# A transformer block with routed experts on one core: sums of the last stage by TensorE, routed rows sent earlier, one bias add moved

## Chip, cores and metric

One of the eight cores of a Trainium2 chip runs the whole kernel as one program. The metric is the device time of one execution in microseconds (us). The engines are TensorE (PE), VectorE (DVE), ScalarE (ACT), GpSimd (POOL) and SyncE (SP); each has its own instruction stream, and they meet on semaphores.

## What is computed

The reference, cut to what matters here (B = 4, T = 1024, D = 128, 16 heads, 8 experts of which 2 are taken for each row, float32):

```python
h = layernorm(x) * (1 + ca) + sa
x = x + ga * (attention(h) @ o_w.T + o_b)          # causal, low-rank q and k
h = layernorm(x) * (1 + cb) + sb
scores = sigmoid(h @ gate_w + bias)
top_scores, top_idx = top_k(scores, 2)              # then divided by their sum
combined = sum over the 2 experts of  w * 0.1 * (gelu(h @ up_w[e] + up_b[e]) @ down_w[e] + down_b[e])
shared   = 0.1 * (gelu(h @ sw_up + sb_up) @ sw_down + sb_down)
out = shared + combined
out = out / (max(abs(out), axis=-1) + 1e-6)
x = x + gb * out
```

The common factor 0.1 drops out in the division; the kernel leaves it out and adds 1e-5 to the maximum instead of 1e-6.

## The kernel before

**Tiling.** The 4096 rows are 32 tiles of 128 rows, or 8 chunks of four tiles (512 rows); one batch is two chunks. A chunk of [128, 4, 128] float32 fills one PSUM bank of 128 x 512. All inputs between the stages stay in SBUF: `x_sb` (residual), `y_all` (attention output, later `xn2`, the second layer norm, and later still `acc`, the output of the shared expert; the three are one buffer), `QK` (q and k parts, later the routed rows, `routed` and `fin`).

**Order of the work.** Everything is unrolled by hand. `plan()` writes one list of steps for a batch (row maxima, exponentials, products with v, and side work), and each engine's `body` walks through the same list and does its part of every step. A batch has four groups of four heads; a step `("exp", q, u, k)` is group q, unit u, k-th bank fill. The last batch carries the side work of the batch before it and the routing of the first three batches (24 tiles, `EARLY`).

**Around the end of attention.** POOL zeroes the upper triangle of each diagonal unit (L913). `SEND_AT` puts the sends of tiles 0 to 3 at four steps of the last group. A send (`dispatch_tile`, L873 to L886) is two indirect DMAs on POOL's queue, one for each of the two experts of a row: 128 rows of 130 float32 from the normalised rows to `routed_dram`, at the positions in `row_at`. `rows_sent` counts them. After the last batch POOL does, in this order (L942 to L951): two adds of the gated output bias to the last batch's `x_sb` (`fetch` with n = 1, L815), the iota `make_dest(2)`, then `rstd2(0)` and `rstd2(1)`, each one power for the second layer norm of a chunk of the last batch, each waiting for DVE's variance; then 56 sends, of tiles 4 to 31. Tiles 24 to 31 belong to the last batch and wait for `positions_done` 2 and for `make_dest(2)`.

Meanwhile PE, ACT and DVE finish the last batch: PE turns `y_all` and multiplies by the output weights (L1205, L1207), DVE adds the residual (L1521, waiting for `y_fetched`, which the bias adds raise), takes the variance (L1529 to L1538), and norms the two chunks (L1720 to L1728, behind `last_rstd`). PE then runs the shared expert for eight chunks (L1330, L1340, L1342), with the turns of the last batch (L1221), its logits and counts in between; DVE's `place(1)` ends with `positions_done` 2 (L1664).

**Slot stage.** The sent rows lie in regions by expert; 39 slots of 256 rows are worked off. SP waits for all sends (`rows_sent`, L732) and for the table of slots, reads the slot's place by a register (L737) and loads its rows (L741). PE turns them (L1376), ACT copies them, PE multiplies up (L1384), ACT does gelu (L1105), PE multiplies down (L1402), DVE scales with the routing weight (L1796), POOL sends the results to `result_dram` (L958).

**Last stage.** SP waits for all results, then loads for each of the eight chunks the results of both experts, [128, 4, 128] each, into `routed[:, 0]` and `routed[:, 1]` (L751, 16 loads), and stores each chunk of `fin` once `fin_done` allows (L755). Per chunk m, POOL adds the first result to `acc` (L971), DVE adds the second (L1812), takes the largest absolute value of each row (L1814), adds `tiny` (L1817, 128 x 4) and takes the reciprocal (L1821); POOL multiplies the sum by the gate into `fin` (L975); ACT scales tiles 2 and 3 by the reciprocal (L1124), DVE tiles 0 and 1 (L1825); DVE adds the residual (L1830). DVE's and POOL's loops run the second half of chunk m - 1 behind the first half of chunk m.

## Time and profile before

| what | value |
|---|---|
| runs | 914.65, 914.98, 910.97 us; median 914.65 |
| profiled execution | 911.14 us, its span 909.4 us |
| mean granted TensorE clock | 0.923 of full |
| PE busy | 782.3 us (86%) |
| DVE busy | 571.8 us (63%) |
| ACT busy | 476.5 us (52%) |
| POOL busy | 375.9 us (41%) |
| chain that ended last | PE 72%, DVE 7%, ACT 6%, DMA 5%, issue 4%, POOL 3% |

All times in the rows are us from the start of the span unless marked ns. A timeline row has its start, its length (merged where "xN" stands behind it), the engine, the line of the kernel, the operation, output and input, and in brackets how long the engine had been idle and what ended that. An f32 product of PE shows as two instructions. The granted clock of TensorE (PEclk) is a share of full speed: 1.00 is 2.4 GHz, 0.50 is 1.2 GHz.

### The profile page before, as it was taken

How to read it: one execution, taken by the hardware profiler on the slowest of the kernel's cores; microseconds unless marked ns; L12 is line 12 of the kernel's file. 1: busy time of each engine (PE TensorE's matmuls, PEld its weight loads, DVE VectorE, ACT ScalarE, POOL GpSimd, SP SyncE). 2: the span in 40 equal slices, each digit the busy share in tenths (PEclk: the TensorE clock that was granted, in tenths of full speed). 3: DMA queues.
4: the chain of work that ended last, by engine and by line, in shares of the span. 5: the costliest groups of instructions: out<-in, count | busy, mean ns of one | idle time of the engine just before them, and what ended most of it. 6: DMA issues, size and time to landing. Idle time of an engine off the chain costs nothing.

```text
span 909.4 us, 17808 instructions
## 1 busy us (share of the span) xinstructions
PE 782.3 (86%) x5402; PEld 463.2 (51%) x5402; DVE 571.8 (63%) x1259; ACT 476.5 (52%) x978; POOL 375.9 (41%) x504
## 2 busy tenths in 40 slices
PE   4639999999899997999999999987998699999800
PEld 4413444444344553344454555333776599999800
DVE  3259877777877795777797887872250144444357
ACT  0300666756766663666666665665453355555401
POOL 2200234221352444243354543254777255555553
PEclk9955799999999999799999999989999699999955
DMA  5161422453222543122453000042111122222172
GB/s 107 36 172 43 134 70 66 119 155 101 76 68 77 153 130 92 50 60 78 132 144 94 16 2 3 1 133 102 51 53 54 46 72 65 71 68 76 30 205 72
DMA packets 87410, 74.41 MB, mean 82 GB/s; under 512 B 10080, under 2 KB 81515, under 8 KB 84898
## 3 DMA queue, kind: packets, MB, share of 16 engines
q1 hardware_dynamic: 80386, 63.83, 25.3%
q0 software_dynamic: 4544, 8.47, 2.9%
q10 hardware_dynamic: 2400, 1.11, 0.7%
q8 instruction: 42, 0.69, 0.3%
q14 instruction: 38, 0.31, 0.1%
HBM read 36.88 MB, written 36.93 MB: 81 GB/s over the span
## 4 chain that ended last, share of the span: by engine, by line
PE 72%; DVE 7%; ACT 6%; DMA 5%; issue 4%; POOL 3%; SPq 1%; ACTq 1%; DVEq 0%; POOLq 0%
PE bank L1183 15%; PE bank L1292 14%; PE bank L1276 12%; PE bank L1384 8%; PE bank L1402 7%; ACT probs L1042 4%; PE bank L1187 3%; POOL routed_rows L884 3%; DMA QK<-qk_parts 2%; PE bank L1330 2%; PE bank L1158 2%; PE bank L1340 2%; PE bank L1302 2%; PE bank L1376 1%; DMA probs<-in_kb 1%
## 5 line engine op out<-in xcount | busy, mean ns | idle before, releaser
L1508 DVE TENSOR_REDUCE rowmax<-bank 128x1 f32<-128x512 f32 (+3 forms) x608 | 363.4, 656 | 111.9 <-PE bank L1187 67.8
L1042 ACT ACTIVATE probs<-bank 128x512 f32<-128x512 f32 (+1 forms) x608 | 301.0, 594 | 113.0 <-PE bank L1276 111.3
L1183 PE MATMUL bank<-QK 72*128 72x512 bf16 (+3 forms) x768 | 223.2, 350 | 19.1 <-DMA QK<-qk_parts 18.3
L1276 PE MATMUL bank<-QK 75*128 75x512 bf16 (+3 forms) x768 | 211.4, 338 | 18.8 <-ACT probs L1042 10.5
L1292 PE MATMUL bank<-probs,vg 128*32 128x512 f32 (+3 forms) x1536 | 149.8, 507 | 1.5 <-POOL probs L913 1.5
L913 POOL TENSOR_SCALAR_AFFINE_SELECT probs<-probs 128x512 f32<-128x512 f32 x128 | 82.3, 653 | 134.8 <-ACT probs L1042 124.9
L1183 PEld LDWEIGHTS bank<-QK 72*128 72x128 bf16 x768 | 69.0, 100 | 132.5 <-DVE rowmax L1508 55.7
L1276 PEld LDWEIGHTS bank<-QK 75*128 75x128 bf16 x768 | 72.5, 101 | 101.2 <-ACT probs L1042 61.5
L958 POOL DMA_INDIRECT routed_results<-QK x78 | 76.7, 983 | 81.5 <-DVE QK L1796 68.3
L1187 PE MATMUL bank<-maskb,identb 128*128 128x128 bf16 (+2 forms) x352 | 90.9, 258 | 0.0
L850 POOL TENSOR_SCALAR gparts<-gmax 128x32 bf16<-128x32 f32 x16 | 4.7, 293 | 192.4 <-DVE gmax L1515 192.4
L1402 PEld LDWEIGHTS bank<-vg,probs 128*128 128x128 f32 x624 | 75.6, 192 | 2.0
L1402 PE MATMUL bank<-vg,probs 128*128 128x128 f32 x624 | 75.8, 275 | 0.0
L1384 PE MATMUL bank<-hT,vg 128*128 128x256 f32 x312 | 75.8, 387 | 0.0
L1292 PEld LDWEIGHTS bank<-probs,vg 128*32 128x32 f32 x1536 | 40.3, 111 | 69.2 <-issue 46.9
L884 POOL DMA_INDIRECT routed_rows<-QK,row_at x64 | 63.8, 996 | 20.1 <-issue 20.1
L1105 ACT ACTIVATE probs<-bank,ubr 128x256 f32<-128x256 f32 x156 | 68.5, 474 | 6.1 <-PE bank L1384 3.8
L1796 DVE TENSOR_SCALAR QK<-bank,QK 128x128 f32<-128x128 f32 x78 | 23.8, 347 | 62.7 <-PE bank L1402 62.7
L1384 PEld LDWEIGHTS bank<-hT,vg 128*128 128x128 f32 x312 | 57.6, 195 | 6.5
L1098 ACT ACTIVATE hT<-bank 128x256 f32<-128x256 f32 x39 | 15.0, 384 | 67.8 <-PE bank L1376 67.8
L1016 ACT ACTIVATE shift<-bank 96x128 bf16<-96x128 bf16 x16 | 4.4, 274 | 72.9 <-PE bank L1194 72.9
L1187 PEld LDWEIGHTS bank<-maskb,identb 128*128 128x128 bf16 x352 | 36.0, 102 | 10.9
(191 smaller groups left out, 790.4 us busy)
## 6 DMA issues: line engine op xcount, KB each, us to landing
routed_rows<-empty_row SPq DMA_DIRECT2D x48, 390.0 KB, 4.2
QK<-qk_parts SPq DMA_DIRECT2D x96, 192.0 KB
qk_parts<-parts SPq DMA_DIRECT2D x16, 384.0 KB, 2.7
QK<-routed_rows SPq DMA_DIRECT2D x39, 130.0 KB, 2.2
QK<-routed_results SPq DMA_DIRECT2D x16, 256.0 KB, 5.2
v_all<-in_down_w SPq DMA_DIRECT2D x8, 256.0 KB, 4.9
probs<-in_up_w SPq DMA_DIRECT2D x1, 2048.0 KB, 7.7
out<-QK SPq DMA_DIRECT2D x8, 256.0 KB, 2.3
```

What stands on the lines that cost most here:

```text
L884: pool.indirect_dma_start(routed_dram, bass.IndirectOffsetOnAxis(ap=row_at[:, r, n:n + 1], axis=0), rows[:, n - n0, r, :], None).then_inc( ...
L913: pool.affine_select(out=pr4[:, u % PR, :, 0:P], in_=pr4[:, u % PR, :, 0:P], compare_op=ALU.is_ge, fill=0.0, base=0, pattern=[[0, HG], [1, ...
L958: pool.indirect_dma_start(result_dram, bass.IndirectOffsetOnAxis(ap=slot_rows[:, k, t, DEST_COL:DEST_COL + 1].bitcast(U32), axis=0), slot_ ...
L1042: act.activation(pr4[:, u % PR, h:h + pack(w), 0:w], exp_bank[XBANK[nx][0]][:, 0:w * pack(w)].rearrange("p (h t) -> p h t", h=pack(w)), AC ...
L1105: act.activation(hact[:, k % 2, m, 0:SLOTS], ps[m][:, 0:SLOTS], ACT.Gelu, bias=ubr[:, k % SCHUNK, m:m + 1]).then_inc(slot_gelu, 1)
L1183: m = mm(bank[:, w * n:w * n + w], QS4[0:KA, q % NG, h0 + n, P * i:P * i + P], KS4[0:KA, q % NG, h0 + n, c0:c0 + w], start=n == 0 or not d ...
L1187: m = mm(bank[:, 0:w * nh].rearrange("p (h s) -> p h s", h=nh)[:, :, w - P:w], identb[:, :], maskb[:, :].unsqueeze(1).broadcast_to([P, nh, ...
L1276: m = mm(exp_bank[bank][:, w * n:w * n + w], KS4[0:KB, q, h + n, P * j:P * j + P], QS4[0:KB, q, h + n, t0:t0 + w], start=True, stop=True)
L1292: m = mm(out_bank[32 * h:32 * h + 32, t0 - CH * c:CH], vg[:, q % 2, j, h, :], pr4[:, u % PR, h, 0:w], start=(j == 0), stop=(j == 4 * c + 3))
L1384: mm(ps[m][:, 0:SLOTS], ur[:, k % 2, P * m:P * m + P], slotT[:, k % 2, :], start=True, stop=True).then_inc(slot_up, 1)
L1402: last = mm(ps[4 + k % 2][:, P * t:P * t + P], hact[:, k % 2, m, P * t:P * t + P], dr[:, k % 2, m, :], start=(m == 0), stop=(m == IT - 1))
L1508: dve.tensor_reduce(rowmax[:, q % 2, h0:h0 + nh, i, c0 // CH], row_bank[RBANK[NR * (q % NG) + f][0]][:, 0:w * nh].rearrange("p (h s) -> p ...
```

## The change

- **Sends.** Behind the last batch POOL first sends tiles 4 to 7, then does `make_dest(2)` and `rstd2(0)`, sends tiles 8 and 9, does `rstd2(1)`, and sends tiles 10 to 31 (`SENT_FIRST`). The function `dispatch` goes.
- **Bias.** The two adds of the output bias to the last batch's `x_sb` move into the second group of that batch, behind steps (1, 2, 0) and (1, 5, 0) (`BIAS_AT`). They raise `last_biased`, for which DVE's residual add of that batch waits in place of `y_fetched`.
- **SP.** The wait for `rows_sent` stands behind the read of the first slot's table entry and no longer ahead of it.
- **Last stage.** PE copies all eight chunks of `acc` into the eight PSUM banks (product with the identity, `start=True`), once DVE has weighted the last slot, and then adds both loaded results of a chunk to its bank by two more products. DVE takes the maximum from PSUM; ACT scales all four tiles from PSUM into `fin`; DVE multiplies by the gate and adds the residual. POOL's loop of this stage goes.

The diff, with most unchanged lines left out:

```diff
--- before.py
+++ after.py
@@ -104,6 +104,8 @@
+SENT_FIRST = (8, 10)
+BIAS_AT = [(1, 2, 0), (1, 5, 0)]
 SEND_AT = {(3, u, 3): n for n, u in enumerate((5, 6, 7, 9))}
@@ -526,6 +528,7 @@
         y_fetched = sem("y_fetched")
+        last_biased = sem("last_biased")
         var2_step = sem("var2_step")
@@ -575,9 +578,7 @@
         summed = sem("summed")
-        rank0_added = sem("rank0_added")
         scaled = sem("scaled")
-        scaled_here = sem("scaled_here")
         gated = sem("gated")
@@ -729,13 +730,14 @@
             res = result_dram.rearrange("(r n p) d -> p r n d", r=2, p=P)
-            sp.wait_ge(rows_sent, 16 * 2 * NT)
             rd = routed_dram.rearrange("(n t p) d -> p n t d", t=ST, p=P)
...
                                    max_val=E * REGION_TILES + E - 2)
+                if isinstance(j, int) and (j, k) == (0, 0):
+                    sp.wait_ge(rows_sent, 16 * 2 * NT)
                 if not isinstance(j, int) or j > 0:
@@ -864,12 +866,6 @@
-            def dispatch(c):
-
-                for n in range(4 * c, 4 * c + 4):
-                    if n >= len(SEND_AT):
-                        dispatch_tile(n)
-
             def dispatch_tile(n):
@@ -916,6 +912,11 @@
                             dispatch_tile(SEND_AT[s[1:]])
+                        if last and s[1:] in BIAS_AT:
+                            pool.wait_ge(norm_done, 2 * B)
+                            xc = x_sb[:, bass.ds(TT * b + 4 * BIAS_AT.index(s[1:]), 4), :]
+                            pool.tensor_tensor(xc, xc, obg[:, bass.ds(b, 1), :].broadcast_to([P, 4, D]), ALU.add)\
+                                .then_inc(last_biased, 1)
                     elif s[0] == "maxstat":
@@ -940,15 +941,16 @@
             batches(pool, body)
+            for n in range(len(SEND_AT), SENT_FIRST[0]):
+                dispatch_tile(n)
             pool.wait_ge(turn_free, BATCH_TURNS)
-            for c in range(2):
-                fetch(B - 1, c, 1, 4 * B)
             make_dest(2)
-            dispatch(0)
             rstd2(0)
+            for n in range(SENT_FIRST[0], SENT_FIRST[1]):
+                dispatch_tile(n)
             rstd2(1)
-            for c in range(1, NC):
-                dispatch(c)
+            for n in range(SENT_FIRST[1], NT):
+                dispatch_tile(n)
@@ -962,19 +964,6 @@
             slot_tiles(pool, send)
-
-
-            for m in range(NC + 1):
-                if m < NC:
-                    pool.wait_ge(results_loaded[m], 32)
-                    a = acc[:, 4 * m:4 * m + 4, :]
-                    pool.tensor_tensor(a, a, routed[:, 0, 4 * m:4 * m + 4, :], ALU.add).then_inc(rank0_added, 1)
-                if m >= 1:
-                    n = m - 1
-                    pool.wait_ge(summed, n + 1)
-                    pool.tensor_tensor(fin[:, n, :, :], acc[:, 4 * n:4 * n + 4, :],
-                                       gates[:, 1, n // 2:n // 2 + 1, :].broadcast_to([P, 4, D]), ALU.mult)\
-                        .then_inc(gated, 1)
@@ -1119,9 +1108,9 @@
                 act.wait_ge(inverted, m + 1)
-                act.wait_ge(gated, m + 1)
-                for t in range(2, 4):
-                    ins = act.activation(fin[:, m, t, :], fin[:, m, t, :], ACT.Copy, scale=amax_inv[:, m % 2, t:t + 1])
+                for t in range(4):
+                    ins = act.activation(fin[:, m, t, :], ps[m][:, D * t:D * t + D], ACT.Copy,
+                                         scale=amax_inv[:, m % 2, t:t + 1])
                 ins.then_inc(scaled, 1)
@@ -1406,6 +1395,19 @@
+            pe.wait_ge(slot_weighted, NS + 2)
+            for m in range(NC):
+                mm(ps[m][:, :], ident[:, :], acc[:, 4 * m:4 * m + 4, :].rearrange("p n d -> p (n d)"),
+                   start=True, stop=False)
+            for m in range(NC):
+                pe.wait_ge(results_loaded[m], 32)
+                for r in range(2):
+                    last = mm(ps[m][:, :], ident[:, :],
+                              routed[:, r, 4 * m:4 * m + 4, :].rearrange("p n d -> p (n d)"),
+                              start=False, stop=(r == 1))
+                last.then_inc(summed, 1)
+
+
         @block.vector
@@ -1516,7 +1518,10 @@
                 dve.wait_ge(turn_filled, t + 1)
-                dve.wait_ge(y_fetched, 2 * (2 * b + c) + 2 - (c + 1 if at_end else 0))
+                if at_end:
+                    dve.wait_ge(last_biased, c + 1)
+                else:
+                    dve.wait_ge(y_fetched, 2 * (2 * b + c) + 2)
                 xc = x_sb[:, bass.ds(TT * b + 4 * c, 4), :].rearrange("p n d -> p (n d)")
@@ -1805,14 +1810,11 @@
             for m in range(NC + 1):
+                cc = m % 2
                 if m < NC:
-                    cc = m % 2
-                    dve.wait_ge(rank0_added, m + 1)
-                    sums = acc[:, 4 * m:4 * m + 4, :]
-                    dve.tensor_tensor(sums, sums, routed[:, 1, 4 * m:4 * m + 4, :], ALU.add).then_inc(summed, 1)
                     dve.wait_ge(summed, m + 1)
-                    dve.tensor_reduce(amax[:, cc, :], sums, AX.X, ALU.max, apply_absolute_value=True)\
-                        .then_inc(fin_step, 1)
+                    dve.tensor_reduce(amax[:, cc, :], ps[m][:, :].rearrange("p (n d) -> p n d", n=4), AX.X, ALU.max,
+                                      apply_absolute_value=True).then_inc(fin_step, 1)
                     dve.wait_ge(fin_step, 2 * m + 1)
@@ -1820,13 +1822,12 @@
                 if m >= 1:
-                    n, cc = m - 1, (m - 1) % 2
+                    n = m - 1
+                    dve.wait_ge(scaled, m)
+                    dve.tensor_tensor(fin[:, n, :, :], fin[:, n, :, :],
+                                      gates[:, 1, n // 2:n // 2 + 1, :].broadcast_to([P, 4, D]), ALU.mult)\
+                        .then_inc(gated, 1)
                     dve.wait_ge(gated, m)
-                    dve.tensor_tensor(fin[:, n, 0:2, :], fin[:, n, 0:2, :],
-                                      amax_inv[:, cc, 0:2].unsqueeze(2).broadcast_to([P, 2, D]), ALU.mult)\
-                        .then_inc(scaled_here, 1)
-                    dve.wait_ge(scaled_here, m)
-                    dve.wait_ge(scaled, m)
                     dve.tensor_tensor(fin[:, n, :, :], fin[:, n, :, :], x_sb[:, 4 * n:4 * n + 4, :], ALU.add)\
```

## Rows read from the trace of the kernel before

**Rows 1.** Busy time by stretches: us, then each engine, PEclk, DMA share, GB/s.

```profile
680.00:720.00 40.00, 27.61 (x166) 22.05 (x165) 1.53 (x5) 12.36 (x24) 21.20 (x22) 0.83 0.20 59
```

**Rows 2.** Chain that ended last, 570 to 725 us: start, us, what.

```profile
652.22 3.44 PE bank L1330 x8
...
706.94 2.27 DMA routed_rows<-QK,row_at
...
710.23 0.39 SPq L741
...
720.15 1.78 PE bank L1402 x16
```

**Rows 3.** Timeline of PE, 596 to 730: start, us, instruction [idle before].

```profile
642.85 0.60 PE L1221 MATMUL bank<-ident,y_all 128*128 128x128 f32 x4
...
700.23 0.39 PE L1342 MATMUL bank<-db_sb,rest 128*128 128x128 f32 x2
...
714.18 3.62 PE L1384 MATMUL bank<-hT,vg 128*128 128x256 f32 x8
...
721.99 1.89 PE L1384 MATMUL bank<-hT,vg 128*128 128x256 f32 x8
```

**Rows 4.** Timeline of POOL, 560 to 725.

```profile
605.14 1.75 POOL L884 DMA_INDIRECT routed_rows<-QK,row_at  x1 [1.17 <-issue]
...
624.78 2.49 POOL L815 TENSOR_TENSOR x_sb<-x_sb,obg 128x512 f32<-128x512 f32 x2 [2.56 <-DVE y_all L1705]
...
630.64 1.05 POOL L865 TENSOR_TENSOR rs<-rs,mhalf 128x4 f32<-128x4 f32 x1 [3.25 <-DVE rs L1538]
...
636.35 1.38 POOL L884 DMA_INDIRECT routed_rows<-QK,row_at  x1 [0.18 <-issue]
```

**Rows 5.** Timeline of POOL, 855 to 910.

```profile
871.24 1.25 POOL L971 TENSOR_TENSOR y_all<-y_all,QK 128x512 f32<-128x512 f32 x1 [5.11 <-DMA QK<-routed_results]
...
894.01 1.26 POOL L975 TENSOR_TENSOR QK<-y_all,gates 128x512 f32<-128x512 f32 x1 [1.69 <-DVE y_all L1812]
```

**Rows 6.** Timeline of DVE, 855 to 910.

```profile
893.96 0.69 DVE L1814 TENSOR_REDUCE amax<-y_all 128x4 f32<-128x512 f32 x1
894.68 0.61 DVE L1817 TENSOR_TENSOR amax<-amax,tiny 128x4 f32<-128x4 f32 x1
895.32 0.18 DVE L1821 RECIPROCAL rs<-amax 128x4 f32<-128x4 f32 x1
895.42 1.35 DVE L1825 TENSOR_TENSOR QK<-QK,rs 128x256 f32<-128x256 f32 x1
...
904.29 0.69 DVE L1830 TENSOR_TENSOR QK<-QK,x_sb 128x512 f32<-128x512 f32 x1
```

**Rows 7.** Timeline of DVE, 596 to 730.

```profile
634.88 0.17 DVE L1538 TENSOR_SCALAR rs<-mv 128x4 f32<-128x4 f32 x1
...
639.31 0.71 DVE L1728 TENSOR_TENSOR y_all<-y_all,wm 128x512 f32<-128x512 f32 x1
...
673.71 0.17 DVE L1664 CAST row_at<-wk 128x16 uint32<-128x16 f32 x1
```

**Rows 8.** Timeline of POOL, 488 to 560.

```profile
534.75 0.64 POOL L913 TENSOR_SCALAR_AFFINE_SELECT probs<-probs 128x512 f32<-128x512 f32 x1 [1.12 <-ACT probs L1042]
```

**Rows 9.** PE by short stretches: us, busy (instructions), PEclk, DMA share, GB/s.

```profile
76.00:77.50 1.50, 1.50 (x6) 0.50 0.00 0
...
584.50:586.00 1.50, 1.22 (x7) 0.79 0.00 0
...
632.50:634.00 1.50, 0.07 (x1) 1.00 0.00 0
...
704.00:705.00 1.00, 0.00 (x0) 0.92 0.20 67
```

**Rows 10.** Instructions on `routed_results`, 855 to 910: ns min/median/max, first and last start.

```profile
L751 SPq DMA_DIRECT2D QK<-routed_results x16: 371/817/1052, 867.4 to 878.8; - x16
```

**Rows 11.** ACT's groups by line and form, 600 to 910: busy us, mean ns.

```profile
L1098 ACT ACTIVATE hT<-bank 128x256 f32<-128x256 f32 x39 | 15.0, 384 | 67.8 <-PE bank L1376 67.8
```

## The prediction

> **What bounds the kernel now.** I read the busy time by stretches first, then the chain of waits, then the timeline of one engine at a time in the two places that the change touches.
>
> The stretch from 680 to 720 us is the first place: TensorE (PE) works 27.61 of 40 us there, at a mean granted clock of 0.83 [rows 1]. The chain shows why. POOL sends the normalised rows to DRAM, two indirect DMAs to a tile of 128 rows. The last one starts at 706.94 and lands 2.27 us later, at 709.21; SP then reads a table entry and issues the first load of a slot only at 710.23; the first down projection of a slot starts at 720.15 [rows 2]. PE's own work of the stage ahead had ended at 700.62 [rows 3]. So the late end of POOL's stream sets the start of the slot stage. That stream: POOL is through with its last triangle at 622.22 (624.78 less the 2.56 it then sat idle), adds the output bias (2.49), does two powers of 1.05, each with a wait for DVE ahead of it, and sends 56 times from 636.35 to 706.94 [rows 2, 4], which is 70.59 / 55 = 1.283 us a send.
>
> The second place is the tail from 871 to 909. Eight chunks go through POOL, DVE, POOL, ACT and DVE; DVE's last add ends at 904.98, 33.74 us after POOL's first add could start at 871.24 [rows 5, 6]: 4.2 us a chunk. DVE is the engine that hardly idles. But part of its time is a stall: POOL's gate product of 894.01 ends at 895.27, and DVE's 128x4 addition of `tiny`, begun at 894.68, ends at 895.29. A small operation of the same 128x4 size took 0.17 at 634.88, where POOL's arithmetic was still [rows 7]. The addition lasts as long as POOL's instruction does.
>
> **The change, part 1: the sends.** The sends of tiles 4 to 7 go right behind the last triangle, the bias add of the last batch goes into its second group, one power comes after tile 7 and the other after tile 9.
>
> The two bias adds, 2.49 us, enter POOL's queue at units 2 and 5 of group 1 (the second). POOL sat 1.12 us idle ahead of the triangle at 534.75 [rows 8], the first behind the new place; an add of 1.25 pushes it by 0.1 to 0.2 us. PE's products run at least two units behind the exponentials, so I count nothing; without that cover it would be 0.2 us, and 2.5 at most if both adds were bare. DVE's last residual add now waits for these adds, long done, and behind that for PE as before.
>
> POOL after the change: first send at 622.22 + 0.18 = 622.4 (0.18 is the idle time ahead of 636.35 [rows 4]). The eighth ends 7 x 1.283 + 0.96 later, at 632.3; the iota and the first power end at 633.6. DVE asks for that power at 635.05 [rows 7], so nobody waits. Four sends from 633.8 to 638.6; the second power to 639.7. DVE's two chunks ran from 635.05 to 640.02, 2.5 each [rows 7]; the second now ends at 642.2. PE turns the first chunk at 642.85 [rows 3] and DVE copies that, behind both chunks, once PE is through at 643.5: about 1 us of slack, so no cost; PE's turn of the second chunk comes 8 us later. The 44 sends left start at 639.9, the last at 639.9 + 43 x 1.283 = 695.1. Tiles 24 to 31 need the second batch of positions, ready at 673.88 [rows 7]; tile 24's turn comes at 639.9 + 28 x 1.283 = 675.8, 1.9 us to spare. Were that gone, the end would still be near 673.9 + 16 x 1.283 = 694.4 plus the delay.
>
> The stream's last start is 706.94 - 695.1 = 11.8 us earlier and lands at 697.4. SP has read its first table entry by then, so the 1.02 us between landing and issue go: first rows in SBUF 2.2 us later, at 699.6. What is late next is PE, whose shared stage ends at 700.62 and does not move. It turns these rows at once, ACT copies them behind its own last copy (701.3 + 0.4), and the up projection follows at 701.7. There the clock matters. Before, it had fallen in the pause, and the first up projection (8 passes) took 3.62 us at 714.18, against 1.89 at 721.99 [rows 3, 9]. With hardly a pause I take the fast figure, 1.73 from start to start. Two up projections and the turns between them end at 705.4, where the chain had 720.15: **14.7 us**. Bounds: 11 (rows late, clock low, so that little more than the sends' gain is left) and 15.2 (PE and ACT the only bound, no wait for a load). I take 14.6.
>
> One row speaks against sends at an even price: beside DVE's work one took 1.75 (605.14) and one 1.38 (636.35) [rows 4], where 0.96 is common. The Trainium skill, page SBUF — State Buffer, section "SBUF: two separate sides", says that the descriptors of a POOL DMA can't be written while DVE runs certain SBUF copies, since both want one port pair; by its figures, 620 ns alone and 3100 beside a copy, an estimate would be a send five times as long. The trace agrees in direction and is far milder. DVE's work from 622 to 640 is mostly statistics and reads of PSUM; I keep the mean of 1.283, which has such hits in it.
>
> **Part 2: the tail.** PE takes both sums: eight products with the identity copy `acc` into eight banks, then two more a chunk add the loaded rows. ACT scales all four tiles out of PSUM; DVE does maximum, `tiny`, reciprocal, gate product and residual add; POOL does nothing.
>
> A 128x512 f32 product costs 3.44 / 4 = 0.86 us [rows 2]. The eight on `acc` run from about 862.3 to 869.2 (times here on the old clock, before part 1), beside the last sends and the loads: no cost. Chunk 0 is loaded at 871.2, when POOL's wait ended [rows 5]; the 16 loads were issued from 867.4 to 878.8 [rows 10], 1.5 us a chunk. PE needs 2 x 0.86 = 1.72 a chunk: first sum at 873.0, second at 874.7, last at 885 to 886. DVE a chunk, from start to start: maximum 0.72 (893.96 to 894.68), `tiny` 0.21 (0.17 and a gap), reciprocal 0.10 (895.32 to 895.42, of its 0.18), gate product 0.72 as for the maximum, residual add 0.61 (0.69 less the same overlap) [rows 6, 7]: **2.36 us**. ACT's four copies of 128x128 are at most 4 x 0.38 = 1.5 (128x256 from PSUM took 0.384 [rows 11]) and lie under DVE's other chunk. So DVE stays the bound: chunks 0 and 1 are under way until 877.1, six rounds of 2.36 lead to 891.2, the last product and add end at 892.7. Before: 904.98. **Gain 12.3 us.** Bounds: 9.5 if `tiny` keeps its 0.6 for another cause (0.4 x 7 less), 12.8 if the maximum is cheaper from PSUM. The stall ended with POOL's instruction, and POOL is out of the stage, so I take 12.3.
>
> **The sum**: 14.6 + 12.3 = 26.9. The profiled execution took 911.14 (span 909.4), so 884.2. The median of the runs, 914.65, lies 3.5 higher, and one run at 910.97; nothing in the trace says what the other two had more. I take half of that and write 886.
>
> **The rivals.** (a) *PE at 1.2 GHz in the tail.* Between the products on `acc` and the first loaded rows PE pauses 2 us. Rows stand on both sides: 1.5 us with next to no work at 632.5 left the clock at 1.00; in the long pause behind 700.6 it had begun to fall by 705; at 584.5 it fell with the engine 81% busy; and at 76 us PE was busy throughout at 0.50 [rows 9]. The Trainium skill, TensorE: Matmul & The Clock Gate, Part 1, calls the lower level the default that activity lifts; the trace agrees with that behind 714, and not at 76. If the low level stays all along, 3.44 a chunk end at 898.7 and the last chunk's 3.7 us behind it at 902.4: part 2 gains 2.5, time 894 to 897. If it rises after a chunk or two, some 2 us are lost, within my forecast.
> (b) *Slow sends.* If each of the 12 sends ahead of the second power takes the worst row, 1.75 + 0.30 [rows 4], the stream is 9.2 us later than I have it; of part 1 are left 2.7 and SP's 1.0: 895 to 897.
> (c) *Slower than before: the clock in the slot loop.* PE now enters it without a pause, after 80 us of work. Should the low level come up there with PE busy, as at 76 [rows 9], a slot costs twice its 3.7 us. The 26.9 us are eaten after eight of the 39 slots and the kernel is slower from there; ten give 884 + 37 = 921. For it: a busy PE at 0.50 exists. Against it: in this very loop the clock was back soon after 718 (1.89 at 721.99 [rows 3]).
> (d) *It doesn't do what it says*: the sends reach tile 24 before its positions. By the floor above that costs under 1 us.
>
> **How the numbers follow.** Forecast 0.80 (880 to 892), (a) 0.10, (b) 0.06, (c) 0.04; (d) lies within the first. Range 880 to 897: both bounds of each part, the 3.5 us between runs, (a) and (b). A measurement of this kernel can tell about 0.5% (4.6 us) from no change: faster 0.95, same 0.02, slower 0.03.
>
> **What would show it.** Sends from 622 on, the last near 695; no pause of PE near 700 over 2 us; the first down projection near 705; in the tail rounds of 2.4 us on DVE, `tiny` under 0.25, PE's sums 1.72 apart. Wrong if the last send is past 700, if PE's clock in the tail is 0.50, or if DVE waits for ACT in each chunk.

## The result and the profile after

The changed kernel takes 885.14 us in the median (882.85 to 886.25, four runs) against 913.55 for the kernel before on the same chip; the ratio is 0.969, 95% interval 0.9657 to 0.9721. The profiled execution took 884.71 us with a span of 882.5 and a mean granted clock of 0.950 (before 911.14, 909.4 and 0.923), 26.43 us less.

Attention ends at another moment in each execution: POOL's last triangle ended between 620.1 and 626.2 us in the fourteen profiles of this study, whatever the kernel. Behind that the stages of the same code repeat within 0.8 us, so all profiles are compared from the last triangle on (before 622.22, after 622.74, both the end of the last `AFFINE_SELECT`), stage by stage:

| stretch | before | after | gain | forecast |
|---|---|---|---|---|
| start of the span to the end of the last triangle | 622.22 | 622.74 | -0.5 | 0 |
| last triangle to the first down projection of a slot | 97.76 | 83.75 | 14.0 | 14.6 |
| first down projection to the last slot weighted by DVE | 142.24 | 142.24 | 0 | 0 |
| last slot weighted to the first sum over loaded results | 9.02 | 9.00 | 0 | 0 |
| first sum to DVE's last addition | 33.74 | 22.02 | 11.7 | 12.3 |
| DVE's last addition to the span's end | 4.42 | 2.75 | 1.7 | 0 |

The rows add up to 26.9, as the span does (909.4 - 882.5); the last row is known to 0.1, as the spans are. What lies around the span was 0.5 longer after.

The busy time of the stretch in [rows 1], after:

```profile
680.00:720.00 40.00, 38.80 (x264) 33.32 (x264) 6.95 (x23) 19.44 (x41) 19.02 (x20) 1.00 0.20 57
```

PE works 38.80 us of 40 where it worked 27.61, at a clock of 1.00 instead of 0.83. POOL's timeline behind the last triangle, which answers to [rows 4]:

```profile
621.51 1.23 POOL L909 TENSOR_SCALAR_AFFINE_SELECT probs<-probs 128x512 f32<-128x512 f32 x2
622.90 0.97 POOL L880 DMA_INDIRECT routed_rows<-QK,row_at  x1 [0.17 <-issue]
...
632.88 1.05 POOL L867 TENSOR_TENSOR rs<-rs,mhalf 128x4 f32<-128x4 f32 x1
...
636.74 1.39 POOL L880 DMA_INDIRECT routed_rows<-QK,row_at  x1 [0.30 <-issue]
...
639.42 1.04 POOL L867 TENSOR_TENSOR rs<-rs,mhalf 128x4 f32<-128x4 f32 x1
...
696.11 0.96 POOL L880 DMA_INDIRECT routed_rows<-QK,row_at  x1 [0.31 <-issue]
```

The engine no longer waits for another one; its stream begins 0.16 us behind the triangle and its last send starts 73.4 us behind it (before 84.7). The slowest of the twelve sends ahead of the second power is the one of 1.39. What the end of the stream releases stands in the chain that ended last, which answers to [rows 2]:

```profile
696.11 2.28 DMA routed_rows<-QK,row_at
...
698.56 0.39 SPq L743
...
699.00 0.29 SPq L737
...
699.75 2.75 DMA QK<-routed_rows
```

The last landing (698.39) and SP's first issue are now 0.17 us apart; the read of the next table entry (L737) stands behind that issue, and the load that follows it is the one that the chain passes through. PE's timeline shows why, and answers to [rows 3]:

```profile
700.74 0.39 PE L1331 MATMUL bank<-db_sb,rest 128*128 128x128 f32 x2
700.96 0.38 PE L1365 MATMUL bank<-ident,QK 128*128 128x128 f32 x2
702.54 0.44 PE L1365 MATMUL bank<-ident,QK 128*128 128x128 f32 x2 [1.20 <-DMA QK<-routed_rows]
702.82 1.89 PE L1373 MATMUL bank<-hT,vg 128*128 128x256 f32 x8
...
706.49 1.95 PE L1391 MATMUL bank<-vg,probs 128*128 128x128 f32 x16
```

PE leaves the shared stage at 701.13 and turns the first slot's rows without a wait, but then wants the second slot's rows before the first up projection, and waits 1.20 us for them. Part of that is a late landing: this load took 2.75 us, and 2.19 in a second profile of the same kernel (more on this under "What in part 1 carries the gain"). The up projection takes 1.89 (3.62 in [rows 3]): the clock did not fall.

The tail on PE and on DVE, which answers to [rows 5, 6]:

```profile
848.78 7.13 PE L1400 MATMUL bank<-y_all,ident 128*128 128x512 f32 x16 [0.70 <-DVE QK L1801]
857.73 1.98 PE L1405 MATMUL bank<-QK,ident 128*128 128x512 f32 x4 [1.81 <-DMA QK<-routed_results]
860.10 12.68 PE L1405 MATMUL bank<-QK,ident 128*128 128x512 f32 x28 [0.39 <-DMA QK<-routed_results]
```

```profile
859.75 0.69 DVE L1816 TENSOR_REDUCE amax<-bank 128x4 f32<-128x512 f32 x1 [11.02 <-PE bank L1405]
...
862.12 0.69 DVE L1816 TENSOR_REDUCE amax<-bank 128x4 f32<-128x512 f32 x1 [1.27 <-PE bank L1405]
...
864.44 0.68 DVE L1816 TENSOR_REDUCE amax<-bank 128x4 f32<-128x512 f32 x1
865.16 0.16 DVE L1819 TENSOR_TENSOR amax<-amax,tiny 128x4 f32<-128x4 f32 x1
...
865.45 0.66 DVE L1827 TENSOR_TENSOR QK<-QK,gates 128x512 f32<-128x512 f32 x1
866.15 0.69 DVE L1831 TENSOR_TENSOR QK<-QK,x_sb 128x512 f32<-128x512 f32 x1
...
879.06 0.69 DVE L1831 TENSOR_TENSOR QK<-QK,x_sb 128x512 f32<-128x512 f32 x1
```

DVE's rounds are 2.32 us, without an idle time between them; `tiny` takes 0.16 (0.61 in [rows 6]); PE is ahead.

### The profile page after: what moved, and what is told of

Same layout as the page of the kernel before. It is cut to its first block, busy times and chain, and to the rows that moved or that the text cites. A ratio compares the mean times of both kernels' runs of the same rounds, so it can differ in the third digit from the quotient of the medians.

```text
span 882.5 us, 17879 instructions
## 1 busy us (share of the span) xinstructions
PE 801.2 (91%) x5450; PEld 470.5 (53%) x5450; DVE 558.4 (63%) x1251; ACT 479.6 (54%) x994; POOL 354.9 (40%) x488
## 4 chain that ended last, share of the span: by engine, by line
PE 72%; ACT 6%; DMA 6%; DVE 5%; issue 5%; POOL 3%; SPq 2%; ACTq 1%; POOLq 0%; DVEq 0%
PE bank L1172 14%; PE bank L1281 14%; PE bank L1265 11%; PE bank L1391 8%; PE bank L1373 8%; ACT probs L1031 5%; PE bank L1176 3%; POOL routed_rows L880 3%; DMA QK<-qk_parts 2%; PE bank L1147 2%; PE bank L1319 2%; PE bank L1291 2%; PE bank L1329 1%; DMA probs<-in_kb 1%; PE bank L1365 1%
## 5 line engine op out<-in xcount | busy, mean ns | idle before, releaser
L1373 PE MATMUL bank<-hT,vg 128*128 128x256 f32 x312 | 73.8, 379 | 0.0
```

What stands on the lines that cost most here:

```text
L1373: mm(ps[m][:, 0:SLOTS], ur[:, k % 2, P * m:P * m + P], slotT[:, k % 2, :], start=True, stop=True).then_inc(slot_up, 1)
```

## The experiments

### Each part by itself

The sends and the bias adds as changed, the tail as before; and the tail as changed, the sends, bias adds and SP's wait as before.

```diff
 # sends only: POOL's, DVE's and ACT's loops of the last stage from the kernel before
-            pe.wait_ge(slot_weighted, NS + 2)
-            for m in range(NC):
-                mm(ps[m][:, :], ident[:, :], acc[...], start=True, stop=False)
...
+                    pool.tensor_tensor(a, a, routed[:, 0, 4 * m:4 * m + 4, :], ALU.add).then_inc(rank0_added, 1)
...
 # tail only: POOL's order behind the last batch from the kernel before
-            for n in range(len(SEND_AT), SENT_FIRST[0]):
-                dispatch_tile(n)
...
+            for c in range(2):
+                fetch(B - 1, c, 1, 4 * B)
             make_dest(2)
+            dispatch(0)
```

> The sends, the bias add and SP's wait as changed, the last stage as before. My theory: the two parts lie one behind the other in time and their gains add. From the end of the last triangle to the first down projection of a slot 84 us (before 97.9, changed kernel 83.9), the tail from the first loaded chunk to DVE's last add 33.7 as before: 14 us below before, ratio 0.985. Rival: part of the sends' gain hangs on the new last stage; then this run gains under 12.

> The last stage as changed, the sends as before. My theory: from the first loaded chunk to DVE's last add 22.0 us in place of 33.7, DVE rounds of 2.32, PE's clock at 1.00 during the sums; 97.9 us from the last triangle to the first down projection. 11.7 us below before, or 13.4 if the 1.7 us that the last store took longer in the profile of before belong to the old tail and are no accident: ratio 0.985 to 0.987. Rival, the clock: if the sums run at 0.50 here, 3.44 us a chunk and a gain of 2 to 3 only.

Sends only: 895.07 us, ratio 0.987 (0.9808 to 0.9932). From the last triangle to the first down projection 83.15 us (14.6 less than before), from the first sum to the last addition 34.48, from there to the end 4.40. Tail only: 898.53 us, ratio 0.9874 (0.9813 to 0.9934); 97.50, 21.77 and 2.78. Each stage gains alone what it gains in the changed kernel, within 0.6 us, so within that the two parts neither help nor hinder each other. The times, known to some 0.6%, could not show that; the stages do. The last stretch was news: the 1.7 us at the very end go with the tail.

### What in part 1 carries the gain

First: the bias adds in the second group, but all sends of tiles 4 to 31 behind both powers, as before. Second: the early sends as changed, but the bias adds between the last triangle and the first send.

```diff
 # bias moved alone
             batches(pool, body)
-            for n in range(len(SEND_AT), SENT_FIRST[0]):
-                dispatch_tile(n)
             pool.wait_ge(turn_free, BATCH_TURNS)
             make_dest(2)
             rstd2(0)
-            for n in range(SENT_FIRST[0], SENT_FIRST[1]):
-                dispatch_tile(n)
             rstd2(1)
...
 # bias put back
             batches(pool, body)
+            pool.wait_ge(norm_done, 2 * B)
+            for c in range(2):
+                xc = x_sb[:, NT - 8 + 4 * c:NT - 4 + 4 * c, :]
+                pool.tensor_tensor(xc, xc, obg[:, B - 1:B, :].broadcast_to([P, 4, D]), ALU.add).then_inc(last_biased, 1)
```

> The changed kernel, but tiles 4 to 7 are sent behind both powers, in the old place; the bias add stays in the second group. My theory: the bias add held nobody up in its old place, since POOL waited for DVE's variance of the second chunk until 634.9 in any case; sends run from about 637 to 708 and the gain of part 1 is only SP's early read, 1 us: 12 to 14 us below before. Rival: the adds pushed the sends by their 2.5 us; then the last send starts near 705 and the run is 15 to 16 us below before.

> The changed kernel, but the two bias adds of the last batch stand behind the last triangle again, ahead of the sends of tiles 4 to 7. My theory: with the sends moved up POOL has no idle time left to hide them, so all sends come 2.5 us later (last start near 698.6), the second slot's rows too, and the first down projection comes 2 to 2.5 us later than in the changed kernel: 24.5 us below before in place of 27. Rival: PE's own work covers it, under 1 us lost.

Bias moved alone: 894.37 us, ratio 0.9859 (0.9808 to 0.9909). POOL's timeline behind the triangle:

```profile
618.86 1.23 POOL L909 TENSOR_SCALAR_AFFINE_SELECT probs<-probs 128x512 f32<-128x512 f32 x2
...
628.50 1.05 POOL L867 TENSOR_TENSOR rs<-rs,mhalf 128x4 f32<-128x4 f32 x1 [5.71 <-DVE rs L1539]
...
634.22 1.38 POOL L880 DMA_INDIRECT routed_rows<-QK,row_at  x1 [0.18 <-issue]
```

The first send starts 14.13 us behind the triangle, as in the kernel before (622.22 to 636.35). The 2.49 us of the adds became idle time ahead of the first power (5.71 against 3.25 in [rows 4]): there they had been hidden behind DVE. The stage gains 2.2 us all the same (95.59). SP's earlier read is 0.8 of it: the first load is issued 0.18 us behind the last landing, where it was 1.02. Another 1.2 is TensorE's clock and no merit of the change: from the first up projection to the first down projection 4.64 us pass (711.04 to 715.68) against 5.81 in the kernel before (714.18 to 719.99). Both enter this at 0.50 behind a pause of 11 to 12 us, but here the clock is back at 713, 3.5 us behind the first turn, and there at 718.5, 6 us behind it.

Bias put back: 888.40 us, ratio 0.9772 (0.9724 to 0.982). The last send starts 75.91 us behind the triangle, 2.54 later than in the changed kernel: with the sends right behind the triangle, the adds are no longer hidden. The first down projection comes 4.83 us later, more than that. PE's timeline, and a stretch of 1 us with the clock as the third number from its end:

```profile
705.47 0.60 PE L1364 MATMUL bank<-ident,QK 128*128 128x128 f32 x2 [3.93 <-DMA QK<-routed_rows]
...
707.11 2.84 PE L1372 MATMUL bank<-hT,vg 128*128 128x256 f32 x8
```

```profile
706.00:707.00 1.00, 0.44 (x3) 0.38 (x3) 0.00 (x0) 0.38 (x1) 0.00 (x0) 0.50 0.47 132
```

Of the excess, about 1 us is the clock, which had fallen to 0.50 behind a pause of 3.93 us, so that the first up projection took 2.84 instead of 1.89; the changed kernel, with a pause of 1.20, kept 1.00. Another 1.7 us are the last send's landing, 3.97 us in this profile against 2.28. The DMA view of this landing (699.06 to 703.03) shows what lies beside it:

```profile
q0 software_dynamic: 64, 0.13, 10.5%
q8 instruction: 1, 0.02, 2.5%
```

The first line is the send itself. The second is one packet of a queue that the view names `instruction`; 2.5% of 16 engines over 3.97 us are 1.6 us, and it started near 700.4. The changed kernel's last send had no such packet beside it. But its load of the second slot had one, near 700.2 (2.75 us to landing), and so had the first load of the kernel with the read behind the wait (next section), near 701.0 (3.41); in the second profile of the changed kernel the packet came near 702.6, behind both landings, and the second load took 2.19. So part of what differs between these profiles is where that packet falls, and 1.7 of the 4.83 us here is no cost of the bias adds. No run moves the packet on purpose: that it delays what lies beside it is read from these profiles, not tested.

### SP's read of the slot table

```diff
             res = result_dram.rearrange("(r n p) d -> p r n d", r=2, p=P)
+            sp.wait_ge(rows_sent, 16 * 2 * NT)
...
-                if isinstance(j, int) and (j, k) == (0, 0):
-                    sp.wait_ge(rows_sent, 16 * 2 * NT)
```

> The changed kernel with one move of the change undone: SP waits for the last routed rows' send before it reads the first entry of the slot table, as in the kernel before. Theory: the read of 1.02 us lies on the path again; from the last send's landing (698.39 in the changed kernel) to the first slot's load 1.2 us instead of 0.17, and the second load, which sets the second turn of the rows, moves by as much; the first product of the down stage comes 1.0 to 1.3 us later behind the last triangle (83.75 us in the changed kernel), and nothing else changes. Rival, TensorE's shared expert, which ends at 701.13, hides the read: no more than 0.3 us later.

886.44 us, ratio 0.9727 (0.968 to 0.9774), which the runs can't tell from the changed kernel. From the last send's landing (698.87) to the first load's issue (699.89) 1.02 us pass, 0.85 more than in the changed kernel. From the triangle to the first down projection it takes 84.84 us: 1.1 more than in the changed kernel's first profile, 1.6 more than in its second (below). PE waits 1.74 us behind its shared stage, for the first slot's rows now. That is not all the read's: this first load took 3.41 us to land, with an `instruction` packet beside it, and 1.2 less would be usual. With a usual landing the second load, issued at 701.09, would have set the first up projection some 0.7 us sooner, which leaves about 0.9 for the read (an estimate from these rows, against the second profile). The read is on the path, as forecast, at the size of the later issue.

### What the products ahead are worth

```diff
-            for m in range(NC):
-                mm(ps[m][:, :], ident[:, :], acc[...], start=True, stop=False)
             for m in range(NC):
                 pe.wait_ge(results_loaded[m], 32)
+                mm(ps[m][:, :], ident[:, :], acc[...], start=True, stop=False)
```

> The changed kernel with one thing moved: the product of `acc` with the identity matrix stands inside the loop over chunks, behind the wait for the chunk's results, so that TensorE does nothing between the last slot's product and the first chunk's results (in the changed kernel the eight products fill 848.78 to 855.91, and the granted clock is 1.00 from 846 to 875). Theory, the products ahead keep the clock up: TensorE enters the tail at a granted clock of 0.50, its three products of a chunk take some 5.2 us instead of 2.6 for the first one or two chunks, and the last addition ends 4 to 6 us later behind the last slot's weighting than in the changed kernel (there 879.75 against 848.73, 31.02 us). Rival, the products ahead are only work off the path: the clock stays 1.00, a chunk costs TensorE 2.6 us instead of 1.7 against DVE's round of 2.32, and the last addition ends 8 x 0.3 + 0.9 = 3.3 us later at most, with a granted clock of 1.00 in the stretch.

890.49 us, ratio 0.9754 (0.969 to 0.9817). From the last slot's weighting (848.89) to the last addition (885.12) 36.23 us, 5.2 more than the changed kernel's 31.02. Stretches with the clock (third number from the end), and PE's timeline:

```profile
858.00:860.00 2.00, 1.84 (x3) 0.84 (x4) 0.00 (x0) 0.00 (x0) 0.00 (x0) 0.50 1.05 300
...
862.00:864.00 2.00, 2.00 (x4) 0.76 (x4) 0.64 (x1) 0.00 (x0) 0.00 (x0) 0.78 1.20 289
864.00:866.00 2.00, 2.00 (x6) 0.95 (x5) 0.46 (x4) 1.14 (x4) 0.00 (x0) 1.00 1.21 291
```

```profile
858.16 2.04 PE L1401 MATMUL bank<-y_all,ident 128*128 128x512 f32 x2 [9.91 <-DMA QK<-routed_results]
859.99 3.33 PE L1404 MATMUL bank<-QK,ident 128*128 128x512 f32 x4
863.16 1.02 PE L1401 MATMUL bank<-y_all,ident 128*128 128x512 f32 x2
```

Behind 9.91 us of idling PE works at 0.50 until about 863. The first sum is finished 14.4 us behind the weighting instead of 11.0. Of these 3.4 us some 2.6 are the clock (the first chunk's three products take 5.16 us, 858.16 to 863.32, and later ones 2.58) and 0.9 the product on `acc` that now stands ahead of the sum. From then on three products a chunk take 2.58 us (863.16 to the same product of the next chunk at 865.73, and alike to the end), against DVE's 2.32: seven rounds of 0.26 make the other 1.8. So about half of the 5.2 us is the clock, and half the eight products themselves, which were off the path when they stood in the pause. The rival (a) of the prediction is a real mechanism. With the products ahead the clock stayed at 1.00 through the sums in nine of the ten profiles that have them; in the tenth it fell in spite of them (last section of the experiments). The Trainium skill, TensorE: Matmul & The Clock Gate, Part 1, calls the lower level the default that activity lifts; the stretches of this run agree.

### What held DVE in the old tail

POOL kept busy beside the changed tail, with products that nobody needs; and the kernel before with `tiny` as a constant, one operand instead of two.

```diff
 # POOL kept busy (on the changed kernel)
+            pool.wait_ge(results_loaded[0], 32)
+            for m in range(13):
+                pool.tensor_tensor(probs[:, CH * m:CH * m + CH]..., qf[:, 0, :]..., gates[:, 1, 0:1, :]..., ALU.mult)
...
 # tiny with one operand (on the kernel before)
-                    dve.tensor_tensor(amax[:, cc, :], amax[:, cc, :], tiny[:, :], ALU.add).then_inc(fin_step, 1)
+                    dve.tensor_scalar(amax[:, cc, :], amax[:, cc, :], 1e-5, None, ALU.add).then_inc(fin_step, 1)
```

> The changed kernel with added work that nobody needs: POOL multiplies 13 tiles of 128x512 in SBUF, all operands its own, from the first chunk's results on. No semaphore of any other engine depends on them. Theory, DVE's instructions that read two operands from SBUF can't run beside POOL's instruction: DVE's rounds grow from 2.32 us to some 4 us as long as POOL is busy (13 x 1.26 = 16.4 us), the addition of `tiny` shows again 0.5 us or more instead of 0.16, and the last addition ends some 7 us later. Rival, in the kernel before DVE only waited for POOL's result: the rounds stay 2.32 us, `tiny` 0.16 and the last addition where it is. Open beside it: from the last addition to the span's end the kernel before takes 4.42 us and the changed one 2.75; if POOL's being busy near the end is what makes that difference, it is above 4 here, and if it is not, it stays at 2.75.

> The kernel before with one instruction in another form: the addition of `tiny` to the four maxima is an addition of a constant (one operand from SBUF) instead of the addition of a tile (two). Theory, the stall of `tiny` comes of its second SBUF operand while POOL works: the instruction falls from 0.60 us to about 0.17, while the kernel's time stays within 0.5% (the round of 4.17 us is set by POOL's product with the gate, which DVE's own addition waits for next). Rival, the instruction is slow for another reason (the wait for the maximum before it): it stays at 0.6.

POOL kept busy: 891.92 us in its one run. POOL works from 858.08 to 876.27. DVE's timeline, a round within that time and a round behind it:

```profile
867.60 0.68 DVE L1822 TENSOR_REDUCE amax<-bank 128x4 f32<-128x512 f32 x1
868.31 0.51 DVE L1825 TENSOR_TENSOR amax<-amax,tiny 128x4 f32<-128x4 f32 x1
...
868.95 1.63 DVE L1833 TENSOR_TENSOR QK<-QK,gates 128x512 f32<-128x512 f32 x1
870.61 1.64 DVE L1837 TENSOR_TENSOR QK<-QK,x_sb 128x512 f32<-128x512 f32 x1
...
876.74 0.68 DVE L1822 TENSOR_REDUCE amax<-bank 128x4 f32<-128x512 f32 x1
877.46 0.16 DVE L1825 TENSOR_TENSOR amax<-amax,tiny 128x4 f32<-128x4 f32 x1
...
877.75 0.66 DVE L1833 TENSOR_TENSOR QK<-QK,gates 128x512 f32<-128x512 f32 x1
878.45 0.69 DVE L1837 TENSOR_TENSOR QK<-QK,x_sb 128x512 f32<-128x512 f32 x1
```

The round is 4.58 us beside POOL (867.60 to 872.18) and 2.31 without it, and the last addition comes 38.40 us behind the weighting instead of 31.02. No data pass between the two engines there, so DVE is not waiting for a result of POOL: the two hinder each other. The products with the gate and the residual additions grow by 1 us each; the maximum, which reads PSUM, does not.

`tiny` as a constant: 914.19 us, ratio 1.0013 (0.9978 to 1.0048). DVE and POOL beside each other:

```profile
905.47 0.69 DVE L1814 TENSOR_REDUCE amax<-y_all 128x4 f32<-128x512 f32 x1
906.19 0.61 DVE L1817 TENSOR_SCALAR amax<-amax 128x4 f32<-128x4 f32 x1
```

```profile
905.51 1.26 POOL L975 TENSOR_TENSOR QK<-y_all,gates 128x512 f32<-128x512 f32 x1 [1.96 <-DVE y_all L1812]
```

The addition still takes 0.61 and ends with POOL's product (906.80 and 906.77). So the theory is half wrong: the stall comes of POOL's instruction, but not of a second operand. The maximum, which here reads SBUF too and began beside the same product, took its usual 0.69. The Trainium skill, Advanced Engine Details and Errata, section "VectorE Performance Modes", lists `tensor_scalar`, the form of this addition, with a mode that takes two read ports and `tensor_reduce` without one; the two rows agree with that. They agree too with the exclusive lock between such DVE instructions and POOL's that the Trainium skill, SBUF — State Buffer, section "SBUF: two separate sides", describes: the addition ends when POOL's product does. The time stays the same, but whether the gate product holds DVE next, as that theory had it, a run in which `tiny` doesn't stall would have to show, and this is none.

### The 1.7 us at the end

```diff
             slot_tiles(pool, send)
+            pool.wait_ge(inverted, NC)
+            pool.memset(below[:, 0:1, :], 1.0)
```

> The changed kernel with one tiny instruction added: POOL fills a 128x64 tile that is not needed any more, behind the last reciprocal (877.3 us in the changed kernel). It tells what the 1.67 us are that the last addition to the span's end became shorter by (4.42 to 2.75). Theory, POOL's last instruction sets the end: in the kernel before and in the two runs with its tail the span ends 6.73 to 6.75 us behind POOL's last product (902.65, 886.57 and 906.77 against spans of 909.4, 893.3 and 913.5), so here it ends near 877.5 + 6.7 = 884.2 on the changed kernel's scale, 4.4 us behind the last addition. Rival, it is the stores or DVE that end the span: 2.75 us, as in the changed kernel.

889.56 us in its one run (its last triangle ended at 625.73, 3 us later than the changed kernel's). POOL's and DVE's last instructions:

```profile
880.62 0.11 POOL L969 MEMSET below<- 128x8 f32 x1 [24.90 <-DVE rs L1826]
```

```profile
882.50 0.69 DVE L1834 TENSOR_TENSOR QK<-QK,x_sb 128x512 f32<-128x512 f32 x1
```

The span ends at 887.7: 4.51 us behind DVE's last addition instead of 2.75, and 7.0 behind POOL's. An instruction of 0.11 us that nobody waits for (it fills 128x8 elements) makes the kernel some 1.8 us longer. So the 1.7 us are POOL's: in the kernel before it had work until 902.65, now it is through long before the end. The instructions at the end of the program show what holds it, first in the kernel before, then in this run:

```profile
L332 POOLq DRAIN  x1: 7770/7770/7770, 901.4 to 901.4; - x1
...
L332 SPq COMPARE_BRANCH  x1: 38/38/38, 907.3 to 907.3; - x1
```

```profile
L334 POOLq DRAIN  x1: 6578/6578/6578, 880.6 to 880.6; - x1
...
L334 SPq COMPARE_BRANCH  x1: 38/38/38, 885.5 to 885.5; - x1
```

POOL's own queue ends with a `DRAIN` that begins with POOL's last instruction and ends about 6.5 us behind it, at 909.1 and 887.2; SP had done with waiting for the stores (its `COMPARE_BRANCH`) at 907.3 and 885.5. In the changed kernel POOL's `DRAIN` runs from 849.9 to 859.1, and SP's wait, at 882.1, is the last. What the 6.5 us are spent on the trace doesn't show.

### A shorter tail, and the second table entry

Beside a second look at the changed kernel: DVE multiplies with the gate straight from PSUM, ACT adds the constant, POOL adds the residual for chunks 0 to 4; and with that, two table entries read ahead of SP's wait.

```diff
 # shorter tail
-                    dve.tensor_tensor(amax[:, cc, :], amax[:, cc, :], tiny[:, :], ALU.add).then_inc(fin_step, 1)
+                dve.tensor_tensor(fin[:, m, :, :], bank4, gates[...], ALU.mult).then_inc(gated, 1)
+                dve.wait_ge(softened, m + 1)
...
+                act.activation(amax[:, m % 2, :], amax[:, m % 2, :], ACT.Copy, bias=1e-5).then_inc(softened, 1)
...
+            for n in range(5):
+                pool.wait_ge(scaled, n + 1)
+                pool.tensor_tensor(fin[:, n, :, :], fin[:, n, :, :], x_sb[...], ALU.add).then_inc(fin_done, 1)
...
 # and the table
+            first_places = [place_of(n) for n in range(2)]
```

> The changed kernel once more, as the measure for the three runs beside it: 885.1 us, 83.75 us from the last triangle to the first product of the down stage, 31.02 us from the last slot's weighting to the last addition, 2.75 us from there to the span's end.

> A possible better tail on top of the changed kernel. DVE takes the maximum and the product with the gate straight from PSUM (one SBUF operand), ScalarE adds the constant 1e-5 in place of `tiny` and scales the product, POOL adds `x_sb` for chunks 0 to 4 and DVE for 5 to 7. Theory: of DVE's instructions only those of the forms that waited for POOL in the run with POOL kept busy (both operands from SBUF) and the addition of the constant can be held up by POOL, and neither is left in the rounds; DVE's round falls from 2.32 to about 0.72 + 0.70 + 0.2 = 1.6 us, TensorE's two products of a chunk (1.72 us) set the pace, and the last addition stands 876.7 - 848.7 = 28.0 us behind the last slot's weighting instead of 31.0; the time is 3 us shorter. Rival, DVE's product from PSUM waits for POOL's additions as well: rounds of 2.3 us or more and a gain under 0.5 us.

> The kernel with the shorter tail and, beside it, the first two entries of the slot table read before SP's wait for the last rows' send (the changed kernel reads one there, and the read of the second, 1.02 us, stands between the first load and the second). Theory: TensorE's wait of 1.20 us for the second slot's rows, which the prediction had not counted, falls to under 0.3; from the last triangle to the first product of the down stage 83.0 us instead of 83.75, and the whole is another 0.75 us shorter. Rival: the second load's landing is set by the transfer (2.75 us against 2.1 to 2.3 for others), not by its issue, and the wait stays above 0.8.

| kernel | us, median | ratio to before (95%) | triangle to first down | weighting to last addition | to the end |
|---|---|---|---|---|---|
| changed kernel again | 883.84 | 0.9699 (0.9662 to 0.9736) | 83.21 | 31.18 | 2.70 |
| shorter tail | 882.41 | 0.9685 (0.9647 to 0.9724) | 83.93 | 28.22 | 3.11 |
| and the table | 882.50 | 0.9665 (0.9623 to 0.9707) | 83.15 | 27.26 | 3.10 |

DVE's timeline with the shorter tail, a full round and the start of the next:

```profile
868.15 0.69 DVE L1828 TENSOR_REDUCE amax<-bank 128x4 f32<-128x512 f32 x1 [0.34 <-PE bank L1417]
868.76 0.68 DVE L1829 TENSOR_TENSOR QK<-bank,gates 128x512 f32<-128x512 f32 x1
...
869.87 0.69 DVE L1828 TENSOR_REDUCE amax<-bank 128x4 f32<-128x512 f32 x1 [0.34 <-PE bank L1417]
```

The round is 1.72 us, DVE waits 0.34 of it for PE, and POOL's additions of 1.27 beside it cost DVE nothing: the rival falls. By the traces the stretch is 3.0 us shorter with the shorter tail, and 3.9 in the next kernel, whose tail is the same; the end gives back 0.4 in both. The 1.0 between the two goes with the clock: in the first of these profiles it was 0.50 from 857 to 859 and back by 860, though PE had paused only 1.89 us behind the eight products, and the first sums were late; in the second it stayed at 1.00. Nothing in the traces says why it fell in the one. The runs can't tell these kernels from the changed one: the intervals overlap, and attention's spread is larger than the gain.

With both table entries read ahead PE's wait for the second slot's rows is gone, but the forecast of 0.75 us for it fails: the stretch of 83.15 is 0.1 shorter than that of the second profile of the changed kernel, in which PE waited 0.65. The 83.75 of the first profile and the 83.93 of the shorter tail each have a load on the path that landed late, in 2.75 and 3.03 us, with an `instruction` packet beside it.

## Why the prediction was right, and where not

**The time**: 886.0 predicted, 885.14 measured. The working on the scale of the profiled execution gave 884.2 against 884.71; but two terms were 0.6 us too large each, attention ended 0.5 later, what lies around the span was 0.5 longer, and 1.7 us that were not in the sum came in. The closeness is in part luck.

**Part 1**, 14.6 forecast, 14.0 measured. The stream went as worked out: both powers within 0.3 us (they end at 633.93 and 640.46, the shift of 0.5 in it), DVE's second chunk waiting 2.48 us for its power without any cost (its copy at 644.07 still waits 0.83 us for PE), the positions ready 2.6 us ahead of tile 24's turn (674.39 against its first send at 677.02), the last send at 73.4 us behind the triangle (forecast 72.9), SP's read off the path, PE's shared stage as what is late next. The step that failed is "the up projection follows at 701.7": PE turns the rows of two slots before the first up projection, and the prediction followed only the first slot's. The bounds said so ("no wait for a load" as the upper one), the sum did not. The up projection came at 702.82, 0.6 us late beside the shift of 0.5. What the step costs hangs on how the second load lands: 2.75 us here. In four profiles of the same sends in which it took 2.10 to 2.22, PE still stood 0.54 to 0.74 us between the two turns, but the stretch was 83.15 to 83.30 long, where the forecast amounts to 705.4 - 622.2 = 83.2, and it was 83.15 with that wait gone. So with a load of the usual length the step that the sum left out costs about 0.1 us, and the 0.6 is mostly the late landing.

**The bias adds**, counted at nothing: right in both places, for another reason in each. In the second group the triangle behind the first add came 0.07 us later, after the shift (535.33 against 534.75). Where they stood before, they were hidden behind DVE, so moving them gains nothing by itself; without their move the early sends would start 2.5 us later.

**Part 2**, 12.3 forecast, 11.7 measured. The rounds were 2.32 us against 2.36, `tiny` 0.16, the products on `acc` and ACT's copies off the path. The step that was mis-sized is "chunks 0 and 1 are under way until 877.1": the first pair of products took 1.98 us instead of 1.72, and PE then waited 0.39 us for the second chunk's results, so that DVE's second maximum began 0.9 us later behind the first sum than worked out; the shorter rounds gave back 0.3. "1.5 us a chunk" of issues was taken for the landing as well; in other runs that wait was 0 to 0.87 us.

**`tiny`**: "lasts as long as POOL's instruction does" is what the runs show, and POOL's leaving was what ended it. The bound of 9.5 for another cause was not needed.

**The end**: no term for it. The sum stopped at DVE's last addition and carried the old 4.42 us over; POOL's being through early is worth 1.7.

**The rivals.** (a) did not come up in the changed kernel; without the products on `acc` ahead the tail is 5.2 us longer, about half of it the clock, and in one later profile the clock fell even with them. (b) the sends kept their pace, one of 1.39 among the first twelve. (c) the slot stage took 142.24 us to the hundredth as before. (d) the positions were ready in time.

## What to carry to other kernels

When a stream ahead of a stage is moved forward, list every wait between the stage's first instruction and its first large product, the second buffer's load included: whichever load lands last is the new start. Work that TensorE can do ahead of its data, in a pause, can be worth more than its own time, because the clock falls in a long pause (5.2 us here, about half of it the clock). Take POOL out of a stage where DVE reads SBUF, or give DVE forms that read PSUM there, and let POOL's last instruction lie well ahead of the end: 6.7 to 7.0 us was too late here, 7.7 to 7.8 (the two shorter tails) was not.

## What was not expected of the hardware

- POOL's `DRAIN` at the end of the program ended about 6.5 us behind POOL's last instruction, and where that was late the span ended with it: 6.7 us behind that instruction in the kernel before and with the old tail in two more kernels, 7.0 behind a fill of 0.11 us.
- An addition of a constant to 128x4 values in SBUF waited for POOL's product like one with two operands (0.61 against 0.16 to 0.17), and a maximum over 128x512 in SBUF beside the same product did not (0.69).
- One packet of the queue `instruction`, 1.0 to 1.6 us long, lay beside each late landing on the path: the last send in 3.97 us instead of 2.28, loads of a slot in 2.75 to 3.41 instead of some 2.2. It fell at another place in each execution.
